# Order and waits of the PSUM fills in the scan of a conv-attention kernel

### What does this kernel compute?

```python
dlt = jnp.einsum('bkrl,kdr->bkdl', dlt, dt_proj_w) + dt_proj_b[None, :, :, None]
dlt = jax.nn.softplus(dlt)
dA = dlt[..., None] * A_log[None, :, :, None, :]
phi = jnp.exp(-jnp.cumsum(dA, axis=3))
dbx = dlt[..., None] * jnp.swapaxes(b, 2, 3)[:, :, None] * xs[..., None]
h = phi * jnp.cumsum(dbx / (phi + 1e-12), axis=3)
y = jnp.einsum('bkdln,bknl->bkdl', h, c) + Ds[None, :, :, None]
```

### What was edited?

The third fill of the next step goes from place 3 (place 4 in slots with preparation) to place 2, ahead of the turn of dtx. A preparation fill goes from before the third fill (place 3) to after it (place 4), each slot has at most one, and the three pieces of a block lie in the slots f-9, f-8 and f-7 (before: f-10, f-9 and f-8, one later for the first two after a short block), where f is the block's first step. On ACT the preparation follows the third gate and precedes the Exp of the third fill. Before the first two fills of a step PE waits once, until all fills so far are taken; before, each of the two waited for its own pair. The semaphores are adapted: one increment of `taken` by 2 covers the third fill and the preparation.

```diff
-        late = n > 0 and blocks[n - 1][2] == 2
-        for T, piece in ((f - 10 + late, ("rows", n)), (f - 9 + late, ("dt", n, 0)), (f - 8, ("dt", n, 1))):
-            prep_in.setdefault(T, []).append(piece)
+        prep_in[f - 9], prep_in[f - 8], prep_in[f - 7] = ("rows", n), ("dt", n, 0), ("dt", n, 1)
...
-        order = prep_in.get(T, []) + [(T + 1, 2)] * valid(T + 1)
+        order = [(T + 1, 2)] * valid(T + 1) + [prep_in[U] for U in (T,) if U in prep_in]
...
+            def wait_both():
+
+                if fills >= 1:
+                    pe.wait_ge(taken, fills)
...
                     if i == 2 and valid(T + 1):
+                        decay_sums(T + 1, 2)
+                    if i == 3 and valid(T + 1):
                         turn_dtx(T + 1)
-                    if i == 3:
-                        for piece in prep_in.get(T, []):
-                            if piece[0] == "rows":
-                                step_rows(piece[1])
-                            else:
-                                steps_of(*piece[1:])
-                    if i == 3 + (T in prep_in) and valid(T + 1):
-                        decay_sums(T + 1, 2)
+                    if i == 4 and T in prep_in:
+                        if prep_in[T][0] == "rows":
+                            step_rows(prep_in[T][1])
+                        else:
+                            steps_of(*prep_in[T][1:])
                     if i == 5 and valid(T + 1):
                         turn_bc(T + 1)
                     if i == 6 and valid(T + 2):
+
+                        wait_both()
                         for j in first_two[T + 2]:
                             decay_sums(T + 2, j)
...
-                for piece in prep_in.get(T, []):
-                    if piece[0] == "rows":
-                        copy_rows(piece[1])
-                    else:
-                        steps_of(*piece[1:])
                 if valid(q):
                     gate_of(q, 2).then_inc(gated, 1)
-                    decay_of_last(q).then_inc(taken, 1)
-                if T + 8 in first_of:
-                    exp_of(first_of[T + 8])
+                if T in prep_in:
+                    if prep_in[T][0] == "rows":
+                        copy_rows(prep_in[T][1])
+                    else:
+                        steps_of(*prep_in[T][1:])
+
+                if valid(q):
+                    decay_of_last(q).then_inc(taken, 1 + (T in prep_in))
...
+                if T + 7 in first_of:
+                    exp_of(first_of[T + 7])
```

More of the change, by code:

```diff
@@ L272, in scan @@
     Q, NB = len(steps), len(blocks)
-    slots = range(-10, Q + 2)
+    slots = range(-9, Q + 2)
     valid = lambda q: 0 <= q < Q
@@ L526, in copy_rows @@
             def copy_rows(n):
[L528 to L532, removed]
+                w, at = CH * blocks[n][2], banks_of(fill_of["rows", n])
+                nc.scalar.activation(dlt[:, 0:w], ps_s[0:B * R, at, 0:w], ACT.Copy).then_inc(dlt_ready, 1)
             def steps_of(n, g):
@@ L542, in steps_of @@
                 nc.scalar.activation(t_exp[:, tiles, 0:w], ps_s[:, at:at + m, 0:w], ACT.Abs, bias=bias).then_inc(soft, 1)
-                nc.scalar.activation(t_lin[:, tiles, 0:w], ps_s[:, at:at + m, 0:w], ACT.Relu, bias=bias).then_inc(taken, 1)
+                nc.scalar.activation(t_lin[:, tiles, 0:w], ps_s[:, at:at + m, 0:w], ACT.Relu, bias=bias).then_inc(soft, 1)
             def exp_of(n):
                 w = CH * blocks[n][2]
-                act.wait_ge(soft, 2 * (n + 1))
+                act.wait_ge(soft, 4 * (n + 1))
                 nc.scalar.activation(t_exp[:, :, 0:w], t_exp[:, :, 0:w], ACT.Exp, scale=-1.0).then_inc(exp_ready, 1)
@@ L567, in _ @@
                         gate_of(q, j).then_inc(taken, 1)
-                for piece in prep_in.get(T, []):
-                    if piece[0] == "rows":
-                        copy_rows(piece[1])
-                    else:
-                        steps_of(*piece[1:])
                 if valid(q):
                     gate_of(q, 2).then_inc(gated, 1)
-                    decay_of_last(q).then_inc(taken, 1)
-                if T + 8 in first_of:
-                    exp_of(first_of[T + 8])
+                if T in prep_in:
[5 more added lines that the diff above has]
+                    decay_of_last(q).then_inc(taken, 1 + (T in prep_in))
+                elif T in prep_in:
+                    if prep_in[T][0] == "rows":
+                        act.wait_ge(dlt_ready, prep_in[T][1] + 1)
+                    else:
+                        act.wait_ge(soft, 4 * prep_in[T][1] + 2 * prep_in[T][2] + 2)
+                    act.sem_inc(taken, 1)
+                if T + 7 in first_of:
+                    exp_of(first_of[T + 7])
         @block.gpsimd
```

### What does the profiler show before the change?

One profiled execution on the slowest core, in us unless ns is written; L12 is line 12 of the kernel. 1 busy time (PEld: TensorE's weight loads), 2 busy tenths in 40 slices (PEclk: granted clock), 3 DMA queues, 4 the chain that ended last, 5 costly groups with the idle time before them and its releaser, 6 DMA issues. The chain is left out here.

```text
span 2829.5 us, 29669 instructions
## 1 busy us (share of the span) xinstructions
PE 2447.8 (87%) x8914; PEld 1280.0 (45%) x8914; DVE 2217.8 (78%) x5825; ACT 1787.3 (63%) x1674; POOL 1513.1 (53%) x955
## 2 busy tenths in 40 slices
PE   6699989899999999999999898999986886579996
PEld 4244444444444444444444444444443443269982
DVE  7388898888888888889888888889898479463336
ACT  2567677777777767777767777777764463513336
POOL 0257777667666666666666666776665266100001
PEclk9589999999999989999999999999998898779996
DMA  1000000000000000000000000000000110101110
GB/s 50 3 0 9 14 12 17 1 26 9 1 1 1 1 1 1 0 9 9 6 16 1 12 9 9 9 9 9 1 1 1 52 25 0 33 1 35 35 40 29
DMA packets 14469, 35.19 MB, mean 12 GB/s; under 512 B 3222, under 2 KB 9934, under 8 KB 13643
## 3 DMA queue, kind: packets, MB, share of 16 engines
q1 hardware_dynamic: 13682, 31.76, 4.0%
q0 software_dynamic: 464, 1.48, 0.2%
q10 hardware_dynamic: 168, 0.06, 0.0%
HBM read 27.82 MB, written 5.48 MB: 12 GB/s over the span
## 5 line engine op out<-in xcount | busy, mean ns | idle before, releaser
L455 PE MATMUL n_ps_sum<-n_hr,s_tri 128*128 128x384 f32 (+1 forms) x2432 | 1094.2, 548 | 140.8 <-DVE n_hr L711 140.8
L711 DVE SCALAR_TENSOR_TENSOR n_hr<-n_ps_sum,n_bcs,n_phi 128x192 f32<-128x192 f32 x2432 | 890.1, 405 | 260.1 <-PE n_ps_sum L455 254.5
L700 DVE SCALAR_TENSOR_TENSOR n_hr<-n_wgt,n_bcs,n_ps_m 127x192 f32<-127x192 f32 x2432 | 881.2, 401 | 0.1
L455 PEld LDWEIGHTS n_ps_sum<-n_hr,s_tri 128*128 128x128 f32 (+1 forms) x2432 | 393.3, 195 | 637.7 <-issue 428.0
L521 ACT ACTIVATE n_wgt<-n_ps_s,s_eps 127x1024 f32<-127x1024 f32 x456 | 491.6, 1112 | 191.6 <-PE n_ps_s L395 189.8
L595 POOL TENSOR_TENSOR n_quarter<-n_quarter,n_hr 127x768 f32<-127x768 f32 x152 | 275.5, 1812 | 589.5 <-DVE n_hr L711 586.9
L395 PE MATMUL n_ps_s<-s_adiag,n_cum 32*127 32x512 f32 x1824 | 492.3, 692 | 46.5 <-ACT n_phi L512 21.2
L505 ACT ACTIVATE n_phi<-n_ps_s 127x2048 f32<-127x2048 f32 x152 | 285.4, 1877 | 203.7 <-PE n_ps_s L395 202.4
L596 POOL TENSOR_TENSOR n_quarter<-n_quarter,n_hr 127x768 f32<-127x768 f32 x152 | 318.9, 2098 | 11.9
L592 POOL TENSOR_TENSOR n_quarter<-n_hr 127x768 f32<-127x768 f32 x152 | 275.9, 1815 | 64.9 <-DVE n_hr L711 56.3
L395 PEld LDWEIGHTS n_ps_s<-s_adiag,n_cum 32*127 32x127 f32 x1824 | 134.7, 195 | 310.3 <-issue 129.5
(11 more groups left out here) (220 smaller groups left out, 3097.9 us busy)
## 6 DMA issues: line engine op xcount, KB each, us to landing
s_tw<-in_tw SPq DMA_DIRECT2D x8, 648.0 KB, 4.9
n_xs<-n_xb SPq DMA_DIRECT2D x6, 576.0 KB, 2.8
p_ti<-in_ti SPq DMA_DIRECT2D x8, 432.0 KB, 4.0
n_xb<-n_xs SPq DMA_DIRECT2D x6, 571.5 KB, 4.1
s_low<-n_xs SPq DMA_DIRECT2D x4, 571.5 KB, 4.1
f_x<-in_x SPq DMA_DIRECT2D x2, 864.0 KB, 8.6
g_x<-in_x SPq DMA_DIRECT2D x2, 864.0 KB, 7.9
c_x<-in_x SPq DMA_DIRECT2D x2, 864.0 KB, 7.4
```

What stands on the lines that cost most here:

```text
L455: nc.tensor.matmul(ps_sum[:, g % 2, 0:2 * E], s.tri[0:rows, k % 2, :], hr[0:rows, b, n0:n0 + 2, :].rearrange("p n e -> p (n e)"), start=Tr ...
L700: ins = v_.scalar_tensor_tensor(hr[0:CH, b, n, :], wgt[0:CH, q % 2, n, :], bcs[0:CH, q % 3, n:n + 1], ps_m[0:CH, q % 2, 0:E], ALU.mult, AL ...
L711: ins = v_.scalar_tensor_tensor(hr[:, b, n, :], ps_sum[:, g % 2, i * E:(i + 1) * E], bcs[:, q % 3, N + n:N + n + 1], phi[:, q % 3, n, :], ...
```

### What were the times without the change?

| | |
|---|---|
| median of 3 runs | 2837.73 us (2832.57 to 2843.98) |
| profiled execution: time, span | 2831.31 us, 2829.5 us |
| PE busy | 2447.8 us (87%) |
| DVE busy | 2217.8 us (78%) |
| ACT busy | 1787.3 us (63%) |
| POOL busy | 1513.1 us (53%) |
| first and last start of the Exp of L505, one in each step | 114.1 and 2151.6 us |

### What did the forecast say?

It took DVE to bound the scan; six-slot blocks stay at about 78.7 us (3.7 won, 3.6 lost), four-slot blocks win a little, some 8 us in all. It predicted 2830 us, 8 times in 10 between 2790 and 2878.

### What happened to the run time?

The edit cost 6.5% of the run time.

The change makes the kernel slower: 3015.49 us (3014.09 to 3019.81, 4 runs) against 2835.15 us, a ratio of 1.0652 (95% interval 1.0587 to 1.0717), some 180 us. In the two later series of runs the kernel before took 2845.3 us (median of 13) and 2846.7 us (median of 7), against which the change costs about 169 us. The profiled execution took 3014.09 us, with a span of 3012.2 us. All of it lies in the scan: from the first to the last Exp of L509 (L505 before) it took 2037.5 us before, 2221.2 us after.

A forecast was written before the change was run, and what follows sets the result against it.

The forecast's parts named there:

- VectorE sets the pace: In the scan DVE is busy but for 254.5 us waiting for running sums, all a new PE order can win.
- The two first fills, issued together: At each step's start: with the third fill earlier, the pair takes about 1.1 us instead of 1.94 us.
- an ordinary slot: Slot without extra work: DVE's pause of 0.53 us goes, 11.5 us become 11.0.
- The logarithm's slot gets 0.6 us longer: PE waits at place 2 until 6.8 us, with a sum and a turn (1.5 us) still to do: 0.6 us more.
- The step-size pieces make ACT end their slots: Pieces between third gate and its Exp: piece one's slot about 14.6 us instead of 13.25, piece two's 13.4 instead of 11.75.
- The pauses of 1.58 us: In a block's two slots with DVE's own preparation work, DVE's pauses of 1.58 us each should go.
- the order's sum: Per six-slot block: about 3.7 us won against 3.6 us lost, so 78.8 us stay at about 78.7.
- the order wins about 8 us: Over the scan: six-slot blocks stay about level, four-slot blocks hide the pieces better, some 8 us won.
- The other side: PE's longer pauses in logarithm and step-size slots bring three or four more low-clock stretches: 2870 us; chance of slower 0.30.

### Why was the prediction wrong?

Predicted were 2830 us, measured 3015.5 us. The main cause of the slowdown is TensorE's clock. The third fill, moved one place ahead, lets PE wait 2.2 us instead of 0.9 for the first gate in every slot in which ACT also makes the logarithm, and behind that wait the granted clock fell to 1.2 GHz in all 19 such slots of the long blocks: such a slot took 16.8 us in the mean, and 13.6 us with the pause filled. Filling that pause with two useless running sums gave back 103 of the 180 us (3015.5 to 2912.6 us), and moving the fill alone in the kernel before cost 85 us (2846.7 to 2932.2 us). A second pause, 1.9 to 2.1 us for the states behind VectorE's scan, in the slot three ahead of a block's first step, was there before; after the change the clock fell behind it 18 times of 19 instead of 11. Filling it too gave another 55 us (2857.6 us), and 55 us in the kernel before (2846.7 to 2791.6 us). The rest of the loss is mainly the new order itself: with the long pauses filled in both kernels they are still 66 us apart.

Point by point:

- **VectorE sets the pace and its waits for running sums are the sum to look at.** Right as to where the loss shows: 164 of the 180 us came as such waits (254.5 to 418.6 us).
- **The two first fills, issued together, cost 1.1 us instead of 1.94, and an ordinary slot goes from 11.5 to 11.0 us.** Right: 1.14 us for the pair, and a median of 10.92 us for these slots (11.24 in the mean, with the clock low in 6 of 19). Their four matmuls use different row groups of the array. The Trainium skill, "TensorE: Matmul & The Clock Gate", Part 3 on packing small matmuls, says that matmuls in different row groups run concurrently; the trace agrees, with one fill at 1.13 us and two at 1.14.
- **The logarithm's slot gets 0.6 us longer by the order.** Right at the full clock: 13.39 us with the pause filled, against 12.72 before, so 0.67. Wrong in the kernel itself: 16.6 us, because of the clock.
- **The step-size pieces make ACT end their slots, at 14.6 and 13.4 us.** Right at the full clock: 14.8 and 13.5 us, the medians of the 10 and 7 slots of the kernel after in which it was up. In the other 9 and 12 the clock was low in part, and the slots mostly took 13.8 to 16.0 us.
- **The pauses of 1.58 us in the two slots with VectorE's preparation go, 3.16 us won.** Half right. With the two long pauses of PE filled, in the kernels after and before, the two slots together took 28.0 us against 29.6, so 1.6 us were won. VectorE's pauses in them shrank from 3.17 to 0.95 us, but 0.7 us of its work had moved into them from other slots of the block. Behind them a new pause came: in one such stretch ACT idled 3.16 us until the rows fill came in its new place, the Exp of the third fill came after it, PE waited 0.84 us for that Exp, and VectorE 1.35 us for the running sum behind it. In the order's sum this is the term that was mis-sized, by 1.6 us in a block of six slots.
- **All in all the order wins about 8 us.** Wrong, it loses. The kernel after with both pauses filled takes 2857.6 us, the kernel before with its one long pause filled 2791.6: 66 us apart. That is the price of the order with the two long pauses filled on both sides. Up to 26 us of it (an estimate: half of the difference between 126 and 74 us of the scan at the lower level) are clock too, since PE's wait of 2.1 us for the Exp of the third fill was followed by low clock in 14 of 19 slots. Against the 2846.7 us of the kernel before in the same series the change costs 169 us; without the 66, 103 us are the clock's at the two pauses.
- **The other side: longer pauses bring three or four more slow stretches, and 2870 us.** Here the prediction failed. The mechanism was named, but priced at three or four falls of 8.9 us each, some 27 to 36 us in all, and left out of the sum. The pause in the logarithm's slot had been worked out, as PE standing behind its sum until 6.8 us into the slot. It comes back in each of 27 blocks, so it was no accident of three or four of them: the clock fell 65 times in the scan instead of 21, and 490 us were at the lower level instead of 204. It cost over 100 us instead of some 30. A price per block should have been set against every block.

What stays open: why the pause for the states behind VectorE's scan was followed by a low clock in 11 of 19 slots before and in 18 of 19 after. A fall earlier in the block is not needed for it: with the logarithm's pause filled the clock was at the full level for 20 us ahead of all these pauses, and still low in 17 of 19 slots. PE's own idle time did grow: the pause from 1.94 to 2.07 us in the median, and the idle time in the 5 us ahead of it from 0.34 to 0.75 us. That this is the reason is likely but not shown; with the same pauses as before, moving only the logarithm's fill gave 14 of 19. Nor does a run separate what the third fill's place, the pieces' place behind it and the common wait of the first two fills each have in the order's 66 us.

### What carries over to other kernels?

Before moving a matmul ahead of other work, ask what it waits for there: a wait that ended 0.9 us after PE arrived becomes one of 2.2 us when 1.3 us of ready work is put behind it, and the price here was not the 1.3 us but 6.8 us at the lower clock behind the wait, which made the slot 3.2 us longer (16.8 us, and 13.6 with the pause filled). If a pause comes back in every block, count its price in every block. A pause that cannot be scheduled away can be filled with matmuls that nobody reads, from operands that are ready and into a bank that is free. That was worth 1.9% here in the kernel before (2791.6 against 2846.7 us), without any change of its order.

### What did the runs show of the hardware?

Pauses of PE of 1.8 to 2.3 us in an otherwise busy stretch were enough for the clock to fall, with 6.8 us at the lower level behind the logarithm's. Of PE's pauses between 1.8 and 2.6 us in the scan, 55 of 63 were followed by a fall within 2 us in the kernel after, 7 of 20 in the kernel before; of those between 0.8 and 1.1 us, 1 of 38 and 3 of 25. The length of the pause alone thus does not decide. The Trainium skill, "TensorE: Matmul & The Clock Gate", section on HAM oscillation, describes a kernel whose clock falls back at each wait of PE in a loop; the traces here agree that a periodic wait brings a periodic fall. The waits of that kernel, some 3 to 5 us for DMA by the page, are longer than the ones measured here.

Small matmuls count as work for this: two turns of dtx in vain, four matmuls of 127x128 and 127x64 in 1.6 us, left the clock low in only 2 of 19 slots in the kernel before, where it had been low in 11.
